# Graph attention over ratings: a per-partition scalar becomes a broadcast second tensor in three VectorE instructions

### What does this kernel compute?

```python
e = item_emb[uv_adjacency]            # (4096, 64, 128)
r = rating_emb[ratings]               # 5 ratings
p = user_emb[nodes]
x = relu(concat([e, r]) @ w1 + b1)
x = relu(x @ w2 + b2)
a = relu(concat([x, p broadcast over the edges]) @ wa1 + ba1)
a = relu(a @ wa2 + ba2)
attn = softmax((a @ wa3 + ba3)[..., 0])
out = einsum('nk,nkd->nd', attn, x)
```

### What was edited?

Three instructions of VectorE multiply or compare a tensor with one scalar per partition, a column of the constants. Each becomes a tensor-tensor instruction whose second input is that column, repeated along the row with stride zero. The operation, the outputs, the waits and the order stay as they are. They run 128 times (one-hot), 32 times (user part) and 64 times (signed attention).

```diff
-                nc.vector.tensor_scalar(onehot[:, q % 2, :], rate_raw[:, q, :],
-                                        cst[:, C_RATING:C_RATING + 1], None, ALU.is_equal
-                                        ).then_inc(s_onehot, 1)
+                nc.vector.tensor_tensor(
+                    onehot[:, q % 2, :], rate_raw[:, q, :],
+                    cst[:, C_RATING:C_RATING + 1].broadcast_to([P, TILE]), ALU.is_equal
+                ).then_inc(s_onehot, 1)
...
-                nc.vector.tensor_scalar(user_s[:], user_x[:], cst[:, C_SGN + 1:C_SGN + 2], None,
-                                        ALU.mult).then_inc(s_us, 1)
+                nc.vector.tensor_tensor(
+                    user_s[:].rearrange("p h d -> p (h d)"),
+                    user_x[:].rearrange("p h d -> p (h d)"),
+                    cst[:, C_SGN + 1:C_SGN + 2].broadcast_to([P, 2 * D]), ALU.mult
+                ).then_inc(s_us, 1)
...
-                            nc.vector.tensor_scalar(attn_s[:], attn[:],
-                                                    cst[:, C_SGN + 2:C_SGN + 3], None, ALU.mult
-                                                    ).then_inc(s_attn_s, 1)
+                            nc.vector.tensor_tensor(
+                                attn_s[:], attn[:],
+                                cst[:, C_SGN + 2:C_SGN + 3].broadcast_to([P, TILE]), ALU.mult
+                            ).then_inc(s_attn_s, 1)
```

### What did one profiled run look like?

The page is one execution under the profiler, slowest core; times in us unless marked ns, Lnnn a source line. Parts: engine busy times, 40 slices in busy tenths (PEclk is TensorE's granted clock), DMA queues, the critical chain, the costliest instruction groups (busy, mean ns, idle before and its releaser), DMA issues.

```text
span 2591.2 us, 50335 instructions
## 1 busy us (share of the span) xinstructions
PE 2429.3 (94%) x9923; PEld 1497.0 (58%) x9923; DVE 1999.4 (77%) x3448; ACT 1370.9 (53%) x2210; POOL 1926.8 (74%) x2022
## 2 busy tenths in 40 slices
PE   5999999999999999999999999999999999999897
PEld 3655665556565565655656556556555655655564
DVE  4677787777887787877878878778787787777788
ACT  2555555545555455555555555555555555555453
POOL 7777777777777777777777777777777777777772
PEclk9999999999999999999999999999999999999998
DMA  3222222222212222122222222222222222222210
GB/s 97 61 61 61 61 58 59 61 59 61 61 55 61 59 61 61 55 61 60 60 61 58 59 60 60 61 61 56 60 61 59 62 60 57 60 60 61 61 56 19
DMA packets 116803, 154.48 MB, mean 60 GB/s; under 512 B 65831, under 2 KB 79086, under 8 KB 116494
## 3 DMA queue, kind: packets, MB, share of 16 engines
q0 software_dynamic: 64576, 132.38, 18.8%
q1 hardware_dynamic: 46094, 18.96, 4.1%
q10 hardware_dynamic: 5952, 1.54, 0.3%
HBM read 150.60 MB, written 2.10 MB: 59 GB/s over the span
## 4 chain that ended last, share of the span: by engine, by line
POOL 41%; PE 36%; issue 14%; DMA 5%; DVE 2%; POOLq 0%; SPq 0%; ACT 0%; DVEq 0%
POOL gathered L400 41%; PE ps_l L778 7%; PE ps_a L811 6%; PE ps_l L704 6%; PE ps_a L704 5%; DMA gathered<-in_item_emb,idx 5%; PE ps_t L761 4%; PE ps_lg L793 2%; PE ps_bc L829 2%; PE ps_l L780 2%; PE ps_a L813 2%; DMA x<-in_node_of_edge 1%; DVE weighted L605 1%; PE ps_m L731 0%; DVE out_T L624 0%
## 5 line engine op out<-in xcount | busy, mean ns | idle before, releaser
L400 POOL DMA_INDIRECT gathered<-in_item_emb,idx x2017 | 1925.5, 955 | 615.5 <-issue 603.0
L472 ACT ACTIVATE x_hi<-ps_l 128x512 fp32r<-128x512 f32 x512 | 305.4, 596 | 637.0 <-PE ps_l L780 634.9
L631 DVE SCALAR_TENSOR_TENSOR a_lo<-ps_a,a_hi 128x512 fp32r<-128x512 f32 x512 | 353.5, 690 | 304.4 <-ACT a_hi L484 304.4
L778 PE MATMUL ps_l<-e,w_f 128*128 128x512 f32 x1024 | 539.5, 609 | 0.6 <-DVE x_lo L616 0.6
L811 PE MATMUL ps_a<-x,wa_f 128*128 128x512 f32 x1024 | 522.1, 591 | 0.6 <-DVE a_lo L631 0.6
L478 ACT ACTIVATE x<-ps_l,b_col 128x512 f32<-128x512 f32 x512 | 351.8, 687 | 264.1 <-PE ps_l L704 248.0
L616 DVE SCALAR_TENSOR_TENSOR x_lo<-ps_l,x_hi 128x512 fp32r<-128x512 f32 x512 | 352.7, 689 | 139.7 <-ACT x_hi L472 134.0
L600 DVE COPY e<-ps_t 128x512 f32<-128x512 f32 x512 | 351.0, 686 | 116.5 <-PE ps_t L761 109.8
L761 PE MATMUL ps_t<-cst,gathered 128*128 128x128 f32 x2017 | 315.8, 279 | 113.5 <-DMA gathered<-in_item_emb,idx 110.6
L780 PE MATMUL ps_l<-onehot,rating_st 128*128 128x512 f32 x512 | 416.7, 814 | 0.0
L813 PE MATMUL ps_a<-ind,user_st 128*128 128x512 f32 x512 | 408.1, 797 | 0.0
(11 more groups left out here) (64 smaller groups left out, 2285.2 us busy)
## 6 DMA issues: line engine op xcount, KB each, us to landing
user_rows<-in_user_emb SPq DMA_DIRECT2D x3968, 0.5 KB
gathered_x<-in_item_emb ACTq DMA_DIRECT2D x2976, 0.5 KB
gathered<-in_item_emb,idx POOLq DMA_INDIRECT x2017
gathered_x<-in_item_emb SPq DMA_DIRECT2D x992, 0.5 KB
rate_raw<-in_ratings SPq DMA_DIRECT2D x128, 80.0 KB
idx<-in_edge_idx SPq DMA_DIRECT2D x128, 8.0 KB
x<-in_node_of_edge SPq DMA_DIRECT2D x1, 2048.0 KB, 14.0
out_rows_dram<-out_rows SPq DMA_DIRECT2D x32, 64.0 KB
```

The costliest lines, as they stand in the source:

```text
L400: return nc.gpsimd.indirect_dma_start(out=dst, out_offset=None, in_=table, in_offset=bass.IndirectOffsetOnAxis(ap=index, axis=0))
L631: nc.vector.scalar_tensor_tensor(a1_lo[:, k, :], ps_a1[:], 0.0, a1_hi[:, k, :], ALU.max, ALU.subtract).then_inc(s_a1_lo, 1)
L778: nc.tensor.matmul(ps_l1[:], w1_f[:, 0, :], e[:, t % 2, :], start=True, stop=False)
```

### What were the times without the change?

| | us |
|---|---|
| median of three runs | 2592.27 (2591.12 to 2593.84) |
| profiled execution, own time | 2592.99 |
| profiled execution, span of the trace | 2591.2 |
| PE busy | 2429.3 (94%) |
| DVE busy | 1999.4 (77%) |
| POOL busy | 1926.8 (74%) |
| ACT busy | 1370.9 (53%) |

### What happened to the run time?

Change in run time: +0.54%.

The changed kernel takes 2606.08 us (median of five runs, 2605.95 to 2608.80) against 2592.94 us for the kernel before on the same chip (five runs, 2591.12 to 2593.84). The ratio is 1.0054, with a 95% interval of 1.0042 to 1.0065: slower by 13.1 us, where 2574 us was forecast.

What follows compares the result with a forecast made beforehand. The prediction took GpSimd's gathers to bound the kernel: about 19 us off their length, nothing charged for VectorE's 45 us more, up to 1 us in the last softmaxes, giving 2574 us, range 2567 to 2589 us.

Steps and rivals of the forecast that it cites:

- GpSimd sets the pace: Whole run: 2017 gathers, 1925.5 us busy, plus 615.5 us before them, fill GpSimd's time from first start to last end.
- TensorE's waits and VectorE's added length cost nothing: TensorE's 110.6 us of waiting at the transposes can give; VectorE's 45 us more is charged nothing, up to 1 us at the end.
- The gathers' excess, mean less median, is 22 us: GpSimd's gathers: mean 955 ns against median 944 ns, over 2017 gathers, makes 22 us of excess.
- the setup's share: Part of the gathers' excess that belongs to the setup, some 3 us; one gather alone took 2.7 us.
- A tensor-tensor instruction doesn't hold a gather: Gathers beside VectorE: scalar form and gather delay each other, broadcast tensor form doesn't; the change should remove about 19 us.
- The strongest way to no gain: Broadcast form holds gathers longer, or late one-hots make TensorE wait: about 2598 us; chances within 0.2% 0.12, slower 0.07.

### Why was the prediction wrong?

The main cause: the tensor form holds up GpSimd's gathers as the scalar form does, and for longer. A gather that begins while VectorE is already well into an instruction with two SBUF inputs (0.04 us or more for the one-hot in its tensor form) waits until that instruction ends. The one-hot grew from 0.48 to 0.68 us, and the gathers that it held lost 19.1 us in all where they had lost 8.4; with the other instructions, the holds went from 21.8 to 34.5 us, and the measured time from 2592.94 to 2606.08 us. With the three instructions replaced by ones of the same length that read one tensor, the comparison and the signs left out, the kernel took 2578.62 us, 27.5 us less than the changed one. With one more tensor-tensor instruction behind each of the 128 one-hots of the kernel before it took 2596.70 us, with a one-input instruction of the same length in its place 2591.65 us.

Point by point:

- **GpSimd sets the pace, since its gathers and the fixed 0.305 us between them fill the run: right.** In the profiled executions of six kernels the span moved with the gathers' busy time within half a microsecond, up and down (from 10.4 us less to 13.0 us more).
- **TensorE's waits and VectorE's added length cost nothing: right.** VectorE got 33 us more to do, not the 45 us that were forecast. With 86.6 us more of it, in an added instruction with one SBUF input, the time was 2591.65 us against 2592.22, ratio 0.9998 (0.9988 to 1.0007).
- **The gathers' excess, mean less median, is 22 us: right in size.** Sorted one by one, the held gathers of the kernel before lost 21.8 us, 1.9 us of it in the setup.
- **All of it but the setup's share, 19 us, comes from the three scalar instructions: wrong.** These account for 11.7 us. The attention's product, a tensor-tensor instruction that the change doesn't touch, held 19 gathers for 7.1 us already in the kernel before.
- **A tensor-tensor instruction doesn't hold a gather: this is the step that failed.** It was read from a single pair, a gather at 1210.47 us of the usual 0.95 us and a tensor-tensor instruction at 1210.63. But the gather had begun 0.16 us before the instruction, and a pair in that order tells nothing: no one-hot of the changed kernel that began behind a gather's start lengthened that gather. A pair of the other order stood in the same trace (timeline of the kernel before):

```profile
2433.43 0.69 DVE L688 TENSOR_TENSOR shifted<-expo,rden 128x512 f32<-128x512 f32 x1
2433.51 1.44 POOL L400 DMA_INDIRECT gathered<-in_item_emb,idx  x1 [0.30 <-issue]
```

  Here, in the kernel before, the same instruction (a tensor and a broadcast column, both in SBUF, as the change makes three more) began 0.08 us ahead of a gather, and the gather took 1.44 us. Twenty gathers of that trace began with more than 0.15 us of this instruction left; 19 are long, and the other began 0.03 us behind its start. The prediction took the delay that the three instructions would stop causing at 19 us; instead their holds grew from 11.7 to 23.7 us.
- **The strongest way to no gain, "the broadcast form holds the gathers too, now for longer", about 2598 us: this is what happened,** and it had been given 0.19 together with all other ways. It came out at 2606 us, 13 us above the kernel before instead of 6. The one-hot's holds grew by a factor of 2.3 (8.4 to 19.1 us), its length by 1.4 (0.48 to 0.68 us): it held hardly more gathers (58 for 54), but each for twice as long (0.33 us for 0.16).

The Trainium skill, page "SBUF — State Buffer", section "Who interferes with whom", states that a VectorE instruction with two SBUF inputs contends with a GpSimd instruction that reads SBUF, because the second input comes through the read interface that the two engines share. The traces agree as far as the inputs go: of 61 gathers that began with more than 0.15 us of the tensor form of the one-hot left 58 were held, of 55 under a one-input instruction of its length none. Nor is it the form of the instruction: the product of the weighted sum, a tensor-tensor instruction with one input in PSUM, held none of the 129 gathers that began so under it in the changed kernel.

What stays open: that what the gather wants in its first 0.12 us is the read of its row numbers, which lie in SBUF, fits all of this, but no run moved or removed that read. Why the scalar form, with one tensor as input, holds a gather as well, no run shows.

### What carries over to other kernels?

Where GpSimd's gathers set the pace, look at which VectorE instructions run when a gather begins: each with two SBUF inputs, or in the scalar form from SBUF to SBUF, held it until its own end if it had begun clearly before the gather, while those with one input from PSUM and one from SBUF, and reductions, did not. Going from the scalar form to a tensor with a broadcast column did not free the gather, and as the hold lasts to the instruction's end, its cost grew faster than its length (2.3 times for 1.4 times). How much a given instruction costs depends on where it falls beside the gathers: an added product of the same length, run as often, held the gathers for 8.6 us in all, the changed one-hot for 19.1 us. To judge whether two engines hold each other up, take all pairs in the trace and sort them by which began first; one pair that shows no delay proves nothing.

### What did the runs show of the hardware?

- The hold depends on the order, and on where the inputs lie. In the changed kernel 1003 gathers began with more than 0.15 us left of copies out of PSUM, products and differences with one input in PSUM, and reductions, and none of them was longer than 0.964 us. Under the weights of the sum, whose two inputs are whole tensors in SBUF, 26 gathers that began over 0.5 us into the instruction were all held, so that it doesn't take a broadcast column; 29 that began within 0.013 us of its start were not.
- A VectorE instruction that begins together with a gather is itself the one that waits: the one-hot that began at 308.70 us, just before a gather, took 0.73 instead of 0.68 us, and the gather its 0.94 us. The lead that an instruction needed to hold a gather differed by form. A tensor-form one-hot that began 0.04 us ahead held it and one 0.01 us ahead did not; a scalar one-hot that began 0.088 us ahead held it and one 0.086 us ahead did not, and was stretched to 0.55 us.
- The scalar form meets a gather at a second point as well. In the kernel before, 11 gathers were too long by the end of a scalar one-hot less the gather's start less 0.82 us (0.6 us in all, at most 0.09 us each), and a scalar instruction that began about 0.54 to 0.74 us behind a gather's start was itself stretched (a one-hot to 0.51 to 0.65 us from 0.48; the user part to 0.56 us from 0.35). In the changed kernel no gather was lengthened at that point by a tensor form, and the user part takes 0.42 to 0.44 us.
- Two instructions of one length and place, one with one SBUF input and one with two, differed by 5.1 us in the kernel's time over 128 of them; in the profiled executions the gathers' busy time differed by 6.0 us (1924.7 against 1930.7 us).
